# Whole-array score matmuls in place of four 32-column strips, in a three-stage attention kernel

## The chip, the cores and the metric

The kernel runs on one core of one Trainium2 chip, in one launch. The metric is device time in microseconds of that core, the median of several executions. One further execution is recorded by the hardware profiler; the durations below come from it.

## The reference

The input `x` is 16 images of 56x56 pixels with 32 channels in f32. Three blocks follow each other, each added to its input:

```python
x = x + _L0_conv_ref(_gn(x), ...)        # norm, attention in 7x7 windows (4 heads), norm, MLP 32-128-32
t = _to_tokens(x)                        # 16 images of 3136 tokens x 32
t = t + _L1_attn_ref(_ln_t(t), ...)      # full attention, one head of 32, over all 3136 tokens of an image
t = t + _L1_ffn_ref(_ln_t(t), ...)       # 16 experts, each takes its 8 best tokens of an image
```

The change is in the second block:

```python
q, k, v = x @ Wq + bq, x @ Wk + bk, x @ Wv + bv
scores = jnp.einsum('bqd,bkd->bqk', q, k) / jnp.sqrt(d)
attn = jax.nn.softmax(scores, axis=-1)
out = jnp.einsum('bqk,bkd->bqd', attn, v) + x
```

## The kernel before, in words

**Stages.** The first block works on 32 chunks of the images (a chunk is 7 pixel rows of 4 images). Its matmuls have many shapes: `L1565`, `L1569` and `L1561` use all 128 rows and columns of TensorE's array, `L1505` uses two strips of 64 columns side by side (its outputs begin at partitions 0 and 64), `L1526` four strips of 32, `L1542` two halves of 64 rows, `L1514` is a transpose on the whole array. An f32 matmul stands in the trace as two passes, a transpose as one. Then a short stage projects queries and keys (`L1775`) and transposes tokens (`L1784`), all on the whole array. The attention loop follows, image after image, then the experts.

**The attention of one image** has 3136 tokens in 25 tiles of 128 (the last has 64). Queries and keys are held as f16 high and low parts, stacked to 96 rows, with two copies of image buffers `q2` and `k2`.

- First scores (`produce`, `L1667`): queries as weights, keys as 448 moving columns; a unit is one query tile by one seventh of the keys, 175 units an image. DVE takes the maximum over each pair of units (`consume`, `L1269`), from four PSUM banks, two pairs deep. This runs 18 pairs ahead, so it belongs partly to the next image.
- Row maxima (`max_row`, `L1679`): four one-column matmuls put the negated maxima on partition 96; ACT copies them as row 97 of the queries (`L890`).
- Second scores (`second_scores`, `L1695`): keys as weights (97 rows), queries as 512 moving columns; one key tile by one chunk of queries. Six chunks have 512 queries, the last has 64: 150 units of 512 columns and 25 of 64 an image. ACT takes the exponentials (`L907`) from three PSUM banks, eight steps of `pk` deep.
- Key sums (`key_sums`, `L1713`; `L1718` for the last chunk): values as weights, 32 columns, four strips at once, one for each quarter of the 512 queries, f32, accumulated in one bank.
- At the end of a chunk ACT copies the sums (`L897`), PE multiplies them by the output weights (`out_values`, `L1728`), DVE divides (`L1288`, `L1291`) and POOL adds them to the tokens (`L638`).

**Order.** The program is written out by hand. An image has 25 turns: a turn is three steps of second scores (6 or 7 units, two key tiles or one a step) interleaved by a table with 3 or 4 pairs of first scores, and then the key sums of the turn before. Each engine has the same list of turns; semaphores `score1`, `ring`, `score2`, `exp` and `av` hand the banks over. The wait of a matmul stands on its weight load, and PE takes its instructions in this order.

**Strips.** In the kernel before, each matmul of first scores, second scores and output products is written as four matmuls of 32 columns of weights, each into its own 32 partitions of the same bank (two in the tile of 64), with the same moving columns; the semaphore is incremented by the last.

Of the kernel before, what the change touches and what calls it, by code (L numbers as in the profile page):

```python
# [32 lines left out]
T = 128  # L33
NT = -(-S // T)
TL = S - (NT - 1) * T
KN = 448
NK = S // KN
QC = 4 * T
# [62 lines left out]
def conv_attention_moe(nc, a, cst_d, out):  # L101

    ctx = ExitStack()
    with ctx:
        ctx.enter_context(nc.allow_non_contiguous_dma("small weights, token rows"))

        def sb(name, shape, dt=F32):
            return ctx.enter_context(nc.sbuf_tensor(name, shape, dt))

        def sem(name):  # L110
            return ctx.enter_context(nc.semaphore(name))
# [27 lines left out]
        wvo = sb("wvo", [128, C + 1])  # L139
# [15 lines left out]
        def carve(n, parts=128):  # L155
            v = arena[0:parts, at[0]:at[0] + n]
            at[0] += n
            assert at[0] <= ARENA
            return v
# [34 lines left out]
        q2 = [xpad[i][:, 0:(S + PAD) // 2].bitcast(F16) for i in range(2)]  # L194
        k2 = [xpad[i][:, S // 2:S + PAD // 2].bitcast(F16) for i in range(2)]
# [6 lines left out]
        ua = carve(T)  # L202
# [11 lines left out]
        wv4 = wsmall[:, :, :, :].rearrange("p k j c -> p (k j c)")[:, 0:4 * (C + 1)]  # L214
# [17 lines left out]
        ps = ctx.enter_context(nc.psum_tensor("ps", [128, 8, 512], F32))  # L232

        def cv(name, parts=128, at_=0):
# [31 lines left out]
        att = {n: sem("attn_" + n) for n in (  # L266
            "load0", "load1", "score1", "ring", "maxall", "mrow", "score2", "exp",
            "av", "acopy", "out", "rden", "o", "tok", "sum", "mean", "diff", "square", "ss", "var", "rstd", "xf")}
# [23 lines left out]
        def tile_rows(t):  # L292
            return T if t < NT - 1 else TL
# [4 lines left out]
        def chunk_cols(c):  # L298
            return min(QC, S - QC * c)
# [33 lines left out]
        for c in range(NQ):  # L333
            n = last_of[c] - first_of[c] + 1
# [21 lines left out]
        def pair_units(u):  # L356

            return range(2 * u, min(2 * u + 2, FP))
# [17 lines left out]
        MB = 4  # L376

        def turn(j, total, banks):

            m = j % banks  # L380
            return m, (j - banks + 1 if j >= banks else -((total - 1 - m) % banks))
# [11 lines left out]
        SB, AVB = 3, 3  # L393
# [17 lines left out]
        def place_of(w, last):  # L411

            return w - int(last and w > row_unit[NQ])
# [1022 lines left out]
        def _(pe):  # L1436
# [36 lines left out]
            for g in range(G):  # L1473
                for h in range(2):
                    r, to = slice(64 * h, 64 * h + 64), 64 * (1 - h)
# [182 lines left out]
            def produce(b, p, u, j, done):  # L1658

                if not (isinstance(done, int) and done <= 0):  # L1660
                    pe.wait_ge(att["ring"], done)
                if u == 0:
                    pe.wait_ge(att[f"load{p}"], b * 56 + 112 - 56 * p)
                for n in pair_units(u):
                    t, m = n // NK, n % NK
                    for r in range(0, tile_rows(t), 32):
                        last = pe.matmul(ps[r:r + 32, MB + 2 * (j % 2) + n % 2, 0:KN], q2[p][0:96, T * t + r:T * t + r + 32],  # L1667
                                         k2[p][0:96, KN * m:KN * m + KN], start=True, stop=True)
                last.then_inc(att["score1"], 1)

            def max_row(b, p, c, w, done=0):
# [11 lines left out]
            def second_scores(b, p, x, i, last_image):  # L1683

                c = steps2[x][0]
                if x == first_of[c] and i == 0:
                    pe.wait_ge(att["exp"], b * NUNIT + 2 + row_unit[c] if c else
                               1 if isinstance(b, int) and b == 0 else b * NUNIT + 2 + row_unit[NQ] - NUNIT)
                w, m, _, _, mine = units[x][i]
                bank, done = turn(place_of(w, last_image), 1 if isinstance(b, int) and b == 0 else NUNIT, SB)  # L1690
                if not (isinstance(b, int) and 1 + b * NUNIT + done <= 0):
                    pe.wait_ge(att["exp"], 1 + b * NUNIT + done)
                for t, at_ in mine:
                    for r in range(0, tile_rows(t), 32):
                        last = pe.matmul(ps[r:r + 32, bank, at_ % QC:at_ % QC + chunk_cols(c)],  # L1695
                                         k2[p][0:97, T * t + r:T * t + r + 32],
                                         q2[p][0:97, QC * c:QC * c + chunk_cols(c)], start=True, stop=True)
                last.then_inc(att["score2"], 1)

            def key_sums(b, p, x, last_image=False):  # L1700
# [21 lines left out]
            def out_values(b, c):  # L1722

                pe.wait_ge(att["acopy"], b * NQ + c + 1)
                n = min(chunk_cols(c), T)
                w = C + 1 if n < T else 4 * (C + 1)
                for r in range(0, n, 32):
                    last = pe.matmul(ps[r:r + 32, AVB, 0:w], ua[:, r:r + 32], wvo[:, :] if n < T else wv4,  # L1728
                                     start=True, stop=True)
                last.then_inc(att["out"], 1)  # L1730

            def image_steps(b, p, first=False, last=False):
                for k in range(NTURN):
                    mine = [(x, i) for x in turns[k] for i in range(len(units[x]))]
                    for place in range(scores_of[k] + 1):
                        if place == OUT_PLACE[scores_of[k]]:
                            for c, late in chunk_ended(k - 2):
                                if not (late and first):
                                    out_values(b - late, c)
                        for j, ahead, u in jobs_at(k, place, last):  # L1740
                            produce(b + ahead, (p + ahead) % 2, u, j, b * NJ + AHEAD + j - 1)
                        if place < scores_of[k]:
                            second_scores(b, p, *mine[place], last)
                    for i, x in enumerate(turns[k - 1]):
                        if k:
                            key_sums(b, p, x, last)
                        elif not first:
                            key_sums(b - 1, 1 - p, x)
                        if i == 0 and k in row_turn and not (last and row_turn[k] == NQ):
                            c = row_turn[k]  # L1750
                            bank, done = turn(row_unit[c], 1 if isinstance(b, int) and b == 0 else NUNIT, SB)
                            if c == NQ:
                                max_row(b + 1, 1 - p, 0, bank, 1 + b * NUNIT + done)
                            else:
                                max_row(b, p, c, bank, 1 + b * NUNIT + done)
# [45 lines left out]
            for u in range(AHEAD):  # L1801
                produce(0, 0, u, u, u - 1)
            max_row(0, 0, 0, 0)
            image_steps(0, 0, first=True)
            for i in range(B // 2 - 1):
                image_steps(i * 2 + 1, 1)
                image_steps(i * 2 + 2, 0)
            image_steps(B - 1, 1, last=True)
            out_values(B - 1, NQ - 2)
            for x in turns[-1]:  # L1810
                key_sums(B - 1, 1, x, True)
            out_values(B - 1, NQ - 1)


# [129 lines left out]
```

## Time and profile before

| | |
|---|---|
| median of 3 runs | 2738.97 us (2732.53 to 2741.71) |
| profiled execution | 2741.71 us, its span 2739.8 us |
| granted TensorE clock, mean | 0.97 |
| PE busy | 2590.0 us, 95% |
| DVE busy | 2273.3 us, 83% |
| ACT busy | 2037.5 us, 74% |
| instructions | 118778, of them 54353 matmuls |

The busy time of PE counts overlapping matmuls once, and their ends are modelled, so a busy PE need not be a PE at its peak. Starts of matmuls are recorded; the distance between starts tells what a unit costs. A timeline row merges instructions of one line that follow each other; its first number is the start of the first. "128*32" is rows times columns of the weights. A row of waits is the waiting engine and line, the one waited for, the sum in us, the times and the longest.

### The profile page before, as it was taken

The numbers are of one execution on the slowest core, as the hardware profiler recorded it, in microseconds if no ns is written. First come the engines' busy times: TensorE is split into PE (matmuls) and PEld (weight loads), VectorE is DVE, ScalarE is ACT, GpSimd is POOL, SyncE is SP. The second block draws the span as 40 slices with busy tenths as digits, with TensorE's granted clock in tenths as the row PEclk, the third lists the DMA queues.
The fourth block names the chain that finished last, engine by engine and source line by source line (L and its number), as shares of the span: only waits on it lengthen the run. The fifth ranks groups of instructions, "written<-read, shape, count | busy, mean of one in ns | idle before, by whom it ended". The sixth has DMA issues, their size and how long they took to land.

```text
span 2739.8 us, 118778 instructions
## 1 busy us (share of the span) xinstructions
PE 2590.0 (95%) x54353; PEld 1609.5 (59%) x54353; DVE 2273.3 (83%) x2944; ACT 2037.5 (74%) x3927; POOL 622.1 (23%) x506
## 2 busy tenths in 40 slices
PE   4799999999788999999999999999999999999987
PEld 3455555555343666666666666666666666666646
DVE  4799999999547888888888888888888888888843
ACT  4588888888743777777777777777777777777762
POOL 0466666666400101101101011011010110110100
PEclk7799999999887999999999999999999999999997
DMA  4000000000075010110100101101001011010003
GB/s 103 7 20 20 26 20 25 20 20 26 25 278 153 3 27 3 27 27 3 27 17 13 27 3 27 27 3 27 19 12 27 3 27 27 3 27 3 3 2 95
DMA packets 92807, 85.93 MB, mean 31 GB/s; under 512 B 61108, under 2 KB 82197, under 8 KB 91285
## 3 DMA queue, kind: packets, MB, share of 16 engines
q1 hardware_dynamic: 92085, 78.29, 10.8%
q8 instruction: 426, 6.98, 1.0%
q14 instruction: 72, 0.59, 0.1%
q10 hardware_dynamic: 224, 0.07, 0.0%
HBM read 39.60 MB, written 32.11 MB: 26 GB/s over the span
## 4 chain that ended last, share of the span: by engine, by line
PE 82%; DVE 8%; ACT 6%; issue 2%; SPq 1%; DMA 1%; POOL 0%; POOLq 0%; ACTq 0%; DVEq 0%
PE ps L1695 20%; PE ps L1667 19%; PE ps L1713 19%; PE ps L1495 3%; DVE arena L1157 3%; PE ps L1775 2%; PE ps L1514 2%; DVE arena L1269 2%; PE ps L1487 2%; PE ps L1505 2%; PE ps L1526 2%; ACT arena L741 1%; PE ps L1542 1%; ACT arena L907 1%; PE ps L1565 1%
## 5 line engine op out<-in xcount | busy, mean ns | idle before, releaser
L1269 DVE TENSOR_REDUCE arena<-ps 128x2 f32<-128x896 f32 (+1 forms) x1408 | 1452.5, 1077 | 217.2 <-PE ps L1667 216.7
L907 ACT ACTIVATE arena<-ps 128x512 f32<-128x512 f32 (+1 forms) x2464 | 1258.8, 604 | 305.4 <-PE ps L1695 304.1
L1695 PE MATMUL ps<-arena 97*32 97x512 f16 x10976 | 875.8, 356 | 5.7 <-ACT arena L907 1.8
L1667 PE MATMUL ps<-arena 96*32 96x448 f16 x10976 | 809.3, 357 | 12.6 <-DVE arena L1259 8.9
L1713 PE MATMUL ps<-arena 128*32 128x128 f32 x19200 | 623.8, 273 | 5.3 <-issue 5.2
L1713 PEld LDWEIGHTS ps<-arena 128*32 128x32 f32 x19200 | 544.5, 110 | 75.2 <-ACT arena L907 16.6
L1695 PEld LDWEIGHTS ps<-arena 97*32 97x32 f16 x10976 | 296.5, 95 | 328.5 <-ACT arena L907 192.5
L1667 PEld LDWEIGHTS ps<-arena 96*32 96x32 f16 x10976 | 269.6, 96 | 228.3 <-DVE arena L1269 101.2
L638 POOL TENSOR_TENSOR tok<-arena,tok 128x128 f32<-128x128 f32 (+1 forms) x112 | 48.1, 429 | 1430.1 <-DVE arena L1291 1430.1
L583 POOL TENSOR_TENSOR arena<-arena 113x784 f32<-113x784 f32 x128 | 192.7, 1505 | 157.1 <-DVE arena L1133 157.1
L578 POOL TENSOR_TENSOR arena<-arena 113x784 f32<-113x784 f32 x128 | 192.7, 1505 | 87.4 <-DVE arena L1122 87.4
L1514 PEld LDWEIGHTS ps<-cst,arena 113*128 113x128 f32 x1024 | 101.8, 143 | 57.0 <-issue 37.1
L1514 PE MATMUL ps<-cst,arena 113*128 113x113 f32 x1024 | 128.5, 269 | 5.2 <-POOL arena L583 3.2
L1495 PE MATMUL ps<-arena 64*49 64x196 f32 x2048 | 117.9, 339 | 12.2 <-DVE arena L1157 9.4
L1115 DVE TENSOR_TENSOR arena<-ps,relb 113x784 f32<-113x784 f32 x128 | 118.9, 929 | 11.4 <-PE ps L1495 11.4
L1122 DVE TENSOR_REDUCE arena<-arena 113x16 f32<-113x784 f32 x128 | 123.8, 967 | 3.4
L1130 DVE TENSOR_REDUCE arena<-arena 113x16 f32<-113x784 f32 x128 | 123.1, 961 | 1.8
L753 ACT ACTIVATE arena<-arena 113x784 f32<-113x784 f32 x128 | 109.7, 857 | 16.8 <-POOL arena L578 16.8
L1495 PEld LDWEIGHTS ps<-arena 64*49 64x49 f32 x2048 | 67.1, 121 | 57.9 <-issue 28.2
L1487 PE MATMUL ps<-arena,cst 64*64 64x392 f32 x384 | 85.2, 521 | 16.1 <-ACT arena L732 14.2
L890 ACT ACTIVATE arena<-ps 1x512 f16<-1x512 f32 (+1 forms) x112 | 60.1, 537 | 45.9 <-PE ps L1679 44.8
L1775 PE MATMUL ps<-arena,wqk 128*128 128x512 f32 (+1 forms) x112 | 74.9, 757 | 16.0 <-DMA arena<-res_scratch 16.0
(188 smaller groups left out, 2450.3 us busy)
## 6 DMA issues: line engine op xcount, KB each, us to landing
arena<-qk_scratch SPq DMA_DIRECT2D x96, 196.0 KB, 4.0
qk_scratch<-arena SPq DMA_DIRECT2D x16, 512.0 KB, 4.0
arena<-ximg SPq DMA_DIRECT2D x16, 400.0 KB, 7.3
arena<-in_x SPq DMA_DIRECT2D x4, 1568.0 KB, 12.9
xa_scratch<-arena SPq DMA_DIRECT2D x32, 196.0 KB, 1.9
res_scratch<-arena SPq DMA_DIRECT2D x32, 196.0 KB, 2.0
arena<-xa_scratch SPq DMA_DIRECT2D x4, 1568.0 KB, 7.9
arena<-res_scratch SPq DMA_DIRECT2D x4, 1568.0 KB, 11.2
```

The source lines that it names most:

```text
L578: pool.tensor_tensor(s3, s3, mx[0:113, u % 2, :].rearrange("p (m o) -> p m o", o=1) .broadcast_to([113, GB * NH, L]), ALU.subtract).then_i ...
L583: pool.tensor_tensor(pr[0:113, i, :].rearrange("p (m k) -> p m k", k=64)[:, :, 0:L], ex[0:113, i, :].rearrange("p (m k) -> p m k", k=L), m ...
L907: act.activation(pk[0:rows, x % DEPTH, QC * m:QC * m + n], ps[0:rows, w % SB, 0:n], ACT.Exp, scale=float(C) ** -0.5).then_inc(att["exp"], 1)
L1122: dve.tensor_reduce(mx[0:113, u % 2, :], sc[0:113, u % 2, :].rearrange("p (m k) -> p m k", k=L), AX_X, ALU.max)\
L1269: dve.tensor_reduce(mxp[0:rows, p, 2 * u:2 * u + k], ps[0:rows, at_:at_ + k, 0:KN], AX_X, ALU.max)\
L1487: last = pe.matmul(ps[r, ZB, 0:CT], cv("mean")[r, r], sq[r, :], start=True, stop=True)
L1495: last = pe.matmul(ps[64 * hf:64 * hf + L, k, NH * L * i:NH * L * (i + 1)], qz[64 * k:64 * k + 64, i, w], kz[64 * k:64 * k + 64, :, w], st ...
L1514: last = pe.transpose(ps[:, PT_ + k, 128 * n:128 * n + 113], pr[0:113, i, 128 * m:128 * m + 128], ident(113))
L1667: last = pe.matmul(ps[r:r + 32, MB + 2 * (j % 2) + n % 2, 0:KN], q2[p][0:96, T * t + r:T * t + r + 32], k2[p][0:96, KN * m:KN * m + KN], s ...
L1695: last = pe.matmul(ps[r:r + 32, bank, at_ % QC:at_ % QC + chunk_cols(c)], k2[p][0:97, T * t + r:T * t + r + 32], q2[p][0:97, QC * c:QC * c ...
L1713: last = pe.matmul(ps[C * g:C * (g + 1), AVB, 0:T], vf[p][:, t, :], pk[:, x % DEPTH, at_ + T * g:at_ + T * (g + 1)], start=(t == 0), stop= ...
L1775: pe.matmul(ps[:, j % 8, 0:w], wqk[:, i, :], by_rows(x, w) if i == 0 else x, start=True, stop=True)\
```

## The change

Each score unit becomes one matmul with 128 columns of weights into all 128 partitions, and each output product one matmul of 128 (64 in the seventh chunk). Key sums and row maxima stay in strips of 32. The last query and key tile is now 128 wide too: its upper 64 columns are padding, and the rows that they give are not read.

```diff
@@ produce
-                    for r in range(0, tile_rows(t), 32):
-                        last = pe.matmul(ps[r:r + 32, MB + 2 * (j % 2) + n % 2, 0:KN], q2[p][0:96, T * t + r:T * t + r + 32],
-                                         k2[p][0:96, KN * m:KN * m + KN], start=True, stop=True)
+                    last = pe.matmul(ps[:, MB + 2 * (j % 2) + n % 2, 0:KN], q2[p][0:96, T * t:T * t + T],
+                                     k2[p][0:96, KN * m:KN * m + KN], start=True, stop=True)
@@ second_scores
-                    for r in range(0, tile_rows(t), 32):
-                        last = pe.matmul(ps[r:r + 32, bank, at_ % QC:at_ % QC + chunk_cols(c)],
-                                         k2[p][0:97, T * t + r:T * t + r + 32],
-                                         q2[p][0:97, QC * c:QC * c + chunk_cols(c)], start=True, stop=True)
+                    last = pe.matmul(ps[:, bank, at_ % QC:at_ % QC + chunk_cols(c)], k2[p][0:97, T * t:T * t + T], q2[p][0:97, QC * c:QC * c + chunk_cols(c)],
+                                     start=True, stop=True)
@@ out_values
-                for r in range(0, n, 32):
-                    last = pe.matmul(ps[r:r + 32, AVB, 0:w], ua[:, r:r + 32], wvo[:, :] if n < T else wv4,
-                                     start=True, stop=True)
-                last.then_inc(att["out"], 1)
+                pe.matmul(ps[0:n, AVB, 0:w], ua[:, 0:n], wvo[:, :] if n < T else wv4, start=True, stop=True)\
+                  .then_inc(att["out"], 1)
```

On PE a turn stands in the program before as follows (`L1695` second scores, `L1713` key sums, `L1667` first scores; the size is the output's partitions by columns):

```order
L1695 MATMUL ps<-arena 32x512 x4
L1713 MATMUL ps<-arena 32x128 x24
L1667 MATMUL ps<-arena 32x448 x8
L1695 MATMUL ps<-arena 32x512 x8
L1667 MATMUL ps<-arena 32x448 x8
L1695 MATMUL ps<-arena 32x512 x8
L1667 MATMUL ps<-arena 32x448 x8
L1695 MATMUL ps<-arena 32x512 x8
L1667 MATMUL ps<-arena 32x448 x8
L1713 MATMUL ps<-arena 32x128 x24
```

and in the changed program, where the lines are `L1693`, `L1710` and `L1666`:

```order
L1693 MATMUL ps<-arena 128x512
L1710 MATMUL ps<-arena 32x128 x24
L1666 MATMUL ps<-arena 128x448 x2
L1693 MATMUL ps<-arena 128x512 x2
L1666 MATMUL ps<-arena 128x448 x2
L1693 MATMUL ps<-arena 128x512 x2
L1666 MATMUL ps<-arena 128x448 x2
L1693 MATMUL ps<-arena 128x512 x2
L1666 MATMUL ps<-arena 128x448 x2
L1710 MATMUL ps<-arena 32x128 x24
```

The order is the same; each unit is one instruction of 128 partitions, and the key sums between them keep their 24 instructions of 32.

Around the last chunk of an image, before (`L1718` short key sums, `L1728` output product):

```order
L1667 MATMUL ps<-arena 32x448 x8
L1718 MATMUL ps<-arena 32x64 x25
L1695 MATMUL ps<-arena 32x512 x4
L1667 MATMUL ps<-arena 32x448 x8
L1695 MATMUL ps<-arena 32x512 x8
L1728 MATMUL ps<-wvo,arena 32x33 x2
L1667 MATMUL ps<-arena 32x448 x8
```

and after, as `L1715` and `L1724`:

```order
L1666 MATMUL ps<-arena 128x448 x2
L1715 MATMUL ps<-arena 32x64 x25
L1693 MATMUL ps<-arena 128x512
L1666 MATMUL ps<-arena 128x448 x2
L1693 MATMUL ps<-arena 128x512 x2
L1724 MATMUL ps<-wvo,arena 64x33
L1666 MATMUL ps<-arena 128x448 x2
```

The short key sums are still in strips of 32, and the output product between two score units is one of 64 partitions. The programs of DVE, ACT and SP are the same, and POOL's is the same in the attention.

## Rows read from the trace of the kernel before

**Rows 1.** the page's busy time and 40 slices, engines and TensorE clock
```profile
PE 2590.0 (95%) x54353; PEld 1609.5 (59%) x54353; DVE 2273.3 (83%) x2944; ACT 2037.5 (74%) x3927; POOL 622.1 (23%) x506
...
PE   4799999999788999999999999999999999999987
...
PEclk7799999999887999999999999999999999999997
```

**Rows 2.** busy time by stretch, one image; the first row names the columns
```profile
core 0: us, PE busy (x) PEld busy (x) DVE busy (x) ACT busy (x) POOL busy (x), PEclk, DMA share, GB/s
...
1213.90:1323.70 109.80, 108.85 (x2704) 69.94 (x2701) 95.11 (x114) 84.30 (x169) 12.06 (x13) 1.00 0.09 18
```

**Rows 3.** PE timeline at 1213.89 and 1323.70 us: start, us, engine, line, shapes, count
```profile
1213.89 0.25 PE L1718 MATMUL ps<-arena 128*32 128x64 f32 x2
...
1323.70 0.25 PE L1718 MATMUL ps<-arena 128*32 128x64 f32 x2
```

**Rows 4.** the page: line, engine, out<-in, shapes, count | busy us, mean ns | idle
```profile
L1695 PE MATMUL ps<-arena 97*32 97x512 f16 x10976 | 875.8, 356 | 5.7 <-ACT arena L907 1.8
L1667 PE MATMUL ps<-arena 96*32 96x448 f16 x10976 | 809.3, 357 | 12.6 <-DVE arena L1259 8.9
L1713 PE MATMUL ps<-arena 128*32 128x128 f32 x19200 | 623.8, 273 | 5.3 <-issue 5.2
```

**Rows 5.** PE timeline, one turn: scores, key sums, scores
```profile
1501.06 0.56 PE L1667 MATMUL ps<-arena 96*32 96x448 f16 x8
1501.44 0.68 PE L1695 MATMUL ps<-arena 97*32 97x512 f16 x8
1502.00 0.56 PE L1667 MATMUL ps<-arena 96*32 96x448 f16 x8
1502.39 0.39 PE L1695 MATMUL ps<-arena 97*32 97x512 f16 x4
1502.61 1.70 PE L1713 MATMUL ps<-arena 128*32 128x128 f32 x56
1504.13 0.39 PE L1695 MATMUL ps<-arena 97*32 97x512 f16 x4
```

**Rows 6.** who waited for whom, all engines, 1200 to 2600 us
```profile
ACT arena L907 <- PE ps L1695: 242.9, 294, 2.1
DVE arena L1269 <- PE ps L1667: 175.1, 281, 2.1
PEld ps L1695 <- ACT arena L907: 149.7, 422, 1.0
...
PEld ps L1667 <- DVE arena L1269: 69.0, 295, 0.6
...
ACT arena L897 <- PE ps L1713: 58.2, 77, 1.3
```

**Rows 7.** PE timeline in the convolution stage, 599 to 603 us
```profile
599.16 0.93 PE L1565 MATMUL ps<-arena,wp 128*128 128x392 f32 x2
600.02 0.65 PE L1505 MATMUL ps<-wp,arena 128*49 128x128 f32 x8
600.59 0.93 PE L1569 MATMUL ps<-arena,wp 128*128 128x392 f32 x2
...
602.04 0.93 PE L1542 MATMUL ps<-arena,w1f 64*128 64x392 f32 x4
602.90 0.99 PE L1514 MATMUL ps<-cst,arena 113*128 113x113 f32 x8
```

**Rows 8.** PE timeline of the projections, 847 to 852 us
```profile
847.04 1.02 PE L1775 MATMUL ps<-arena,wqk 128*128 128x512 f32 x2
847.90 0.63 PE L1784 MATMUL ps<-cst,arena 128*128 128x128 f32 x4
```

**Rows 9.** PE timeline at 988 us: 64-column second scores in a row
```profile
988.16 0.75 PE L1695 MATMUL ps<-arena 97*32 97x64 f16 x64
988.72 1.36 PE L1667 MATMUL ps<-arena 96*32 96x448 f16 x16
```

## The prediction

> **What bounds the kernel now.** I read the page first, then busy time by stretch, the groups by line, the PE timeline of one turn, the table of waits, and last the timeline of other stages, where whole-array matmuls already stand beside narrow ones. PE is busy 95% of the span, at 9 in nearly every slice, and the changed lines are its three largest groups [rows 1, 4]. That could be a modelled number, since matmuls overlap, so it has to be compared with what PE streams. One image takes 109.8 us, from one `L1718` start to the next [rows 3]; in it DVE is busy 95.1 and ACT 84.3 us, at a granted clock of 1.00, the 2.4 GHz level [rows 2]. By the starts in [rows 5], two first-score units (eight 448-column matmuls) take 0.38 us, so 0.19 each; one second-score unit of four 512-column matmuls takes 0.22; the key sums' 56 records, fourteen sets of four, take 1.52, so 0.109 a set. The four matmuls of a unit thus run beside each other: a mean duration of 356 ns [rows 4] is latency, not cost. Per image there are 175 first-score units, 150 second-score units of 512 columns and 25 of 64, and 300 sets of key sums (19200 records / 16 images / 4). The 64-column unit takes 0.56 / 16 = 0.035 us [rows 9]. Streaming: 175 x 0.188 + 150 x 0.215 + 25 x 0.035 + 300 x 0.109 = 98.7, with the short key sums, the output products and what the row maxima cost in the open about 102 us. So PE streams 102 of 109.8 us, and stands still for 7 to 8, 0.3 a turn. PE is the bound; the rest are PE's own waits for ACT and DVE inside a turn.
>
> **What the change takes away.** Three of four score matmuls and their loads go. A unit still streams its 448 or 512 columns once: 512 columns at 2.4 per ns are 0.213 us, and the unit takes 0.22 already. So nothing comes off the streaming time. What a unit of four costs over its columns is 0.002 to 0.007 us. I take 0.003 for 325 units, less 0.9 us an image (0 to -1.5).
>
> **What it adds: a change of array shape at each border of a turn.** Before, scores, row maxima and key sums all use 32-column strips; scores to key sums 1502.39 to 1502.61, key sums to scores 1504.13, with no gap beyond the columns, and the next weights are loaded under the running matmul [rows 5]. After, scores use all 128 columns and key sums 32-column strips. Such borders stand in the convolution stage [rows 7]. `L1565` and `L1569` use the whole array, `L1505` two 64-column strips. `L1565` is two passes of 392 columns; a pass of 512 takes 0.43 us (two from 847.04 to 847.90, next to another whole-array line, no gap [rows 8]), so 392 take 0.33. From `L1565` to `L1505` are 0.86 us, 0.20 over two passes. From `L1505` to `L1569`, the other direction, are 0.57 for four sets of 128 columns at 0.109, 0.13 over. Both have a stop plus a weight load in the open, of 128 and of 49 columns. The difference, 0.07 for 79 columns, gives 0.0009 us a column of f32: loads of 0.11 and 0.04, and a stop of 0.09 in both. `L1542` to `L1514`, again a change of shape, has the same 0.86 for two passes [rows 7]. I take 0.095 for a change, in either direction.
> The trace agrees with the Trainium skill here: "TensorEngine Tiling (Array Packing)", section Tiling Modes, Key Properties, says that going to another tiling mode drains the engine, while changing only the tile does not.
>
> Counted in the order of the changed program: 25 turns an image, so 25 changes into the key sums and 25 back, and 2 around the 64-row output product of the seventh chunk: 52.
> - Stops: 52 x 0.095 = 4.9 us an image.
> - The first score weights of a turn now load in the open. The trace has no f16 load of 128 columns. A turn's restart after a wait, 1502.00 to 1502.39, is 0.01 longer than the same pair unstopped, 1501.06 to 1501.44 [rows 5], for 32 columns; four times that is 0.05, half the f32 load of 128 columns. Bounds 0.01 and 0.11. 25 x 0.05 = 1.3 (0.3 to 2.7).
> - The first key-sum weights, 32 columns f32, 0.03: 25 x 0.03 = 0.7.
> - Four strips start up to 0.02 apart, and the array waits for the last before it changes: 0.4 (0.2 to 0.5).
> - The 64-column second scores stream 0.027 us and take 0.035; behind loads of 0.05 they take 0.055: 25 x 0.02 = 0.5 (0 to 1.9 with 0.11).
> - Where a unit's load waits for ACT or DVE, the longer load follows the wait: 0.04 each. The waits are 422 + 295 in 12.8 images [rows 6], 56 an image; but ACT then still has other finished scores to work on, so only the last wait of a turn moves the key sums: 25 x 0.7 x 0.04 = 0.6 (0 to 2.3).
> - What the present waits can swallow. ACT waits for PE's second scores 294 times and for its key sums 77 times in about 320 turns, DVE for first scores 281 times [rows 6]: nearly every turn both stand idle until PE comes back from the key sums, and their chains start from there. PE's later waits in the turn are for those chains and move along with them. Only DVE's backlog in the turns where it did not idle can be used: -0.6 (0 to -3).
>
> The three output sets of strips that become one matmul are worth nothing: a 132-column product takes as long either way, inside the scores. Waits, semaphores and the work of the other engines are the same, as is everything outside the attention loop.
> Sum: 4.9 + 1.3 + 0.7 + 0.4 + 0.5 + 0.6 - 0.9 - 0.6 = 6.9 us an image, 16 images 110 us. The profiled execution took 2741.7 (span 2739.8); with 110 it is 2852, and from the median of the runs, 3 lower, 2849. I take 2850.
> By the Trainium skill, "TensorE: Matmul & The Clock Gate", Part 2, Weight-path perf modes, a non-f32 load of all 128 weights can use the fast load, about twice as quick; if that is on, the sum would be some 20 to 30 us lower. No row here shows such a load.
>
> **Rivals.**
> 1. The stops vanish in PE's waits. PE stands 7 to 8 us an image, as much as is added; if ACT and DVE were the real pace, the time would grow only by what is left, 0 to 3 us an image: 2740 to 2790. For it: DVE is busy 95 of 109.8 us. Against: ACT and DVE both idle at the start of nearly every turn [rows 6].
> 2. Faster. The stop might belong to f32 passes or to the lines in [rows 7], and not to a change from 128 to 32 columns in general, or be hidden by the reordering of loads. Then each unit saves what it has over its columns, 0.003 to 0.005, and its last strip's delay of 0.02 for ACT and DVE at a turn's start: 1.0 to 1.5 us an image, 2715 to 2725. It decides if the changes of shape cost under 0.03 us each. Against: both directions and three pairs of lines show the same 0.09.
> 3. Whole-array loads are not hidden at all. Then each of 350 units pays 0.05: 17 us an image, and with the stops 380 us: 3120. Against: `L1775` loads 128 columns before each pass, and two passes still take 0.86 us [rows 8].
> The Trainium skill speaks for this third one: the same TensorE page, Part 3, says that a load overlaps a running matmul only when its row group differs. The trace does not bear it out, as those loads all use the same 128 rows.
>
> **How the numbers follow.** Forecast 0.75, rival 1 0.10 (of it 0.04 within 0.3%), rival 2 0.06, rival 3 0.04, and 0.05 for the forecast's mechanism with loads near their upper bound. The low ends of all terms give 4.9 + 0.3 + 0.7 + 0.2 - 1.5 - 3.0 = 1.6 us an image (+26), the high ends 4.9 + 2.7 + 0.7 + 0.5 + 1.9 + 2.3 = 13 (+208). Not all fall together: I take 2795 to 2905. 0.3% is 8 us, about what a measurement of this kernel tells from none: faster 0.06, within 0.05, slower 0.89.
>
> **What would show it.** An image of 115 to 118 us; at each border the next line 0.09 to 0.10 us later than its predecessor's columns allow (0.31 from the last second score's start to the key sums, where 0.22 stand now), and the first interval behind the border longer by the weight load; the same DVE and ACT busy time, with more idle time waiting for PE; the score units 0.19 and 0.215 apart inside a turn. It is wrong if the borders show no gap (rival 2), if the gaps are there and the waits inside a turn shrink as much (rival 1), or if units inside a turn lie 0.24 and 0.27 apart (rival 3).

## The result, and the profile after

The changed kernel takes 2802.6 us (median of 4, 2801.5 to 2803.9) against 2740.2 before; the ratio is 1.0233, its 95% interval 1.0213 to 1.0254. It is 62 us slower where 110 were forecast. The page of the changed kernel, its busy time and the lines that answer to [rows 1, 4]:

```profile
PE 2660.3 (95%) x37393; PEld 1496.1 (53%) x37393; DVE 2274.3 (81%) x2944; ACT 2036.9 (73%) x3927; POOL 621.9 (22%) x506
...
L1693 PE MATMUL ps<-arena 97*128 97x512 f16 x2800 | 821.9, 356 | 3.8 <-ACT arena L907 1.2
L1666 PE MATMUL ps<-arena 96*128 96x448 f16 x2800 | 772.3, 358 | 11.3 <-DVE arena L1259 8.9
L1710 PE MATMUL ps<-arena 128*32 128x128 f32 x19200 | 625.4, 275 | 0.0
```

There are 17000 matmuls fewer than before, and the two score lines are busy 91 us less (875.8 + 809.3 before, 821.9 + 772.3 now), though PE as a whole is busy 70 us longer: busy time tells little here. DVE and ACT do the same work. One image, again between two starts of the short key sums (columns as in [rows 2]; first the stretch, then PE, PEld, DVE, ACT and POOL busy):

```profile
1221.97:1335.49 113.52, 113.35 (x1641) 63.18 (x1640) 95.22 (x114) 84.34 (x169) 12.09 (x13) 1.00 0.09 16
```

113.5 us where it was 109.8: 3.7 more, and 16 times that is 59, nearly the whole difference. (Images of the kernel before differ by up to 1 us, and this is one of the longer ones: over the twelve images from 1104.3 to 2416.3 us their mean is 109.3, in the changed kernel, from 1108.5 to 2469.0, it is 113.4.) DVE has 95.2 and ACT 84.3 us in it, as before. The PE timeline of one turn, which answers to [rows 5]:

```profile
1521.24 0.55 PE L1666 MATMUL ps<-arena 96*128 96x448 f16 x2
1521.63 0.38 PE L1693 MATMUL ps<-arena 97*128 97x512 f16 x1
1521.94 1.74 PE L1710 MATMUL ps<-arena 128*32 128x128 f32 x56
1523.61 0.39 PE L1693 MATMUL ps<-arena 97*128 97x512 f16 x1
1523.84 0.35 PE L1666 MATMUL ps<-arena 96*128 96x448 f16 x1
```

The last second score starts at 1521.63 and the key sums at 1521.94, 0.31 us later where 0.22 stood; the key sums' 56 records are followed by scores after 1.67 us instead of 1.52. The first unit behind the border takes 0.23 where a unit in the middle of a turn takes 0.22. Waits of 1200 to 2600 us, which answer to [rows 6]:

```profile
ACT arena L907 <- PE ps L1693: 271.9, 285, 1.4
DVE arena L1269 <- PE ps L1666: 219.0, 272, 1.2
PEld ps L1693 <- ACT arena L907: 150.8, 445, 0.5
...
PEld ps L1710 <- ACT arena L907: 107.9, 282, 0.4
...
PEld ps L1666 <- DVE arena L1269: 59.0, 296, 0.3
PEld ps L1693 <- issue: 29.3, 148, 0.2
```

PE's own waits for ACT and DVE inside the scores are about as many, and shorter at the longest: 0.5 and 0.3 us where 1.0 and 0.6 stood. ACT and DVE wait longer for PE, as idle engines do when PE is the bound. New is a wait for "issue": PE stands before a second score's weight load in 148 places although nothing that the profile shows holds it. These are borders of shape. So is nearly all of the row of `L1710`, 282 times before key sums, where the kernel before had 38 for `L1713`: the profile puts these to ACT, whose exponentials the key sums have to wait for. Below, halving ACT's work leaves the row as it is, 253 times in eleven images both ways, so ACT is not what holds PE there.

### The profile page after: what moved, and what is told of

Same layout as the page of the kernel before. It is cut to its first block, busy times and chain, and to the rows that moved or that the text cites. A ratio compares the mean times of both kernels' runs of the same rounds, so it can differ in the third digit from the quotient of the medians.

```text
span 2801.0 us, 84858 instructions
## 1 busy us (share of the span) xinstructions
PE 2660.3 (95%) x37393; PEld 1496.1 (53%) x37393; DVE 2274.3 (81%) x2944; ACT 2036.9 (73%) x3927; POOL 621.9 (22%) x506
## 3 DMA queue, kind: packets, MB, share of 16 engines
q8 instruction: 294, 4.82, 0.7%
## 4 chain that ended last, share of the span: by engine, by line
PE 85%; ACT 6%; DVE 5%; issue 1%; SPq 1%; DMA 1%; POOL 0%; POOLq 0%; ACTq 0%; DVEq 0%
PE ps L1710 21%; PE ps L1693 21%; PE ps L1666 20%; PE ps L1495 3%; DVE arena L1157 3%; PE ps L1770 2%; PE ps L1514 2%; PE ps L1487 2%; PE ps L1505 2%; PE ps L1526 2%; ACT arena L741 1%; PE ps L1542 1%; PE ps L1569 1%; PE ps L1565 1%; PE ps L1548 1%
## 5 line engine op out<-in xcount | busy, mean ns | idle before, releaser
L1693 PE MATMUL ps<-arena 97*128 97x512 f16 x2800 | 821.9, 356 | 3.8 <-ACT arena L907 1.2
L1666 PE MATMUL ps<-arena 96*128 96x448 f16 x2800 | 772.3, 358 | 11.3 <-DVE arena L1259 8.9
L1710 PE MATMUL ps<-arena 128*32 128x128 f32 x19200 | 625.4, 275 | 0.0
L1710 PEld LDWEIGHTS ps<-arena 128*32 128x32 f32 x19200 | 512.9, 110 | 140.8 <-ACT arena L907 138.9
L1693 PEld LDWEIGHTS ps<-arena 97*128 97x128 f16 x2800 | 245.7, 97 | 397.6 <-ACT arena L907 200.9
L1666 PEld LDWEIGHTS ps<-arena 96*128 96x128 f16 x2800 | 220.2, 98 | 267.6 <-DVE arena L1269 91.9
L890 ACT ACTIVATE arena<-ps 1x512 f16<-1x512 f32 (+1 forms) x112 | 60.1, 537 | 54.0 <-PE ps L1678 52.6
L897 ACT ACTIVATE arena<-ps 128x128 f32<-128x128 f32 (+1 forms) x112 | 30.2, 270 | 85.1 <-PE ps L1710 78.4
```

The lines of the kernel that those rows point to most:

```text
L1666: last = pe.matmul(ps[:, MB + 2 * (j % 2) + n % 2, 0:KN], q2[p][0:96, T * t:T * t + T], k2[p][0:96, KN * m:KN * m + KN], start=True, stop= ...
L1693: last = pe.matmul(ps[:, bank, at_ % QC:at_ % QC + chunk_cols(c)], k2[p][0:97, T * t:T * t + T], q2[p][0:97, QC * c:QC * c + chunk_cols(c) ...
L1710: last = pe.matmul(ps[C * g:C * (g + 1), AVB, 0:T], vf[p][:, t, :], pk[:, x % DEPTH, at_ + T * g:at_ + T * (g + 1)], start=(t == 0), stop= ...
```

## The experiments

All times are medians beside the kernel before on the same chip; it took 2738 to 2739 us there.

### Is it the border, or the wide matmul?

Three kernels have other numbers of borders. `e1_out_only` is the kernel before with this edit alone:

```diff
-                for r in range(0, n, 32):
-                    last = pe.matmul(ps[r:r + 32, AVB, 0:w], ua[:, r:r + 32], wvo[:, :] if n < T else wv4,
-                                     start=True, stop=True)
-                last.then_inc(att["out"], 1)
+                pe.matmul(ps[0:n, AVB, 0:w], ua[:, 0:n], wvo[:, :] if n < T else wv4, start=True, stop=True)\
+                  .then_inc(att["out"], 1)
```

> Only the output product becomes a whole-array matmul (seven an image); both scores stay in strips of 32, as in the kernel before. That makes 14 changes of shape an image in place of none. If each change of shape stops PE for 0.096 us, and the f32 weights of 128 columns then load in the open (0.11 six times): 14 x 0.096 + 0.65 + 0.2 = 2.2 us an image, 16 images 35 us, 2775 us; if PE's later waits for ACT in the same turn take half of it, 2757. If the stop belonged to the change of the score matmuls themselves and not to the border between shapes: 2740, no change.

Measured: 2754.4 us, ratio 1.005 (1.0032 to 1.0068), 16 us more: seven matmuls an image in place of 26 make the kernel slower. PE timeline around one of them:

```profile
1457.81 0.39 PE L1695 MATMUL ps<-arena 97*32 97x512 f16 x4
1458.13 0.49 PE L1727 MATMUL ps<-wsmall,arena 128*128 128x132 f32 x2
1458.55 0.40 PE L1695 MATMUL ps<-arena 97*32 97x512 f16 x4
```

From the last second score to the output product are 0.32 us instead of 0.22, and from the product, two passes of 132 columns (0.22), to the next score 0.42, with its weight load and the second stop in the open. That is 0.3 us for a pair of borders, 2 us an image or 34 in all, of which 16 arrive at the end. Where the rest goes is shown further down.

`e2_first_only` makes the first scores whole and leaves the second in strips; against the kernel before:

```diff
-                    for r in range(0, tile_rows(t), 32):
-                        last = pe.matmul(ps[r:r + 32, MB + 2 * (j % 2) + n % 2, 0:KN], q2[p][0:96, T * t + r:T * t + r + 32],
-                                         k2[p][0:96, KN * m:KN * m + KN], start=True, stop=True)
+                    last = pe.matmul(ps[:, MB + 2 * (j % 2) + n % 2, 0:KN], q2[p][0:96, T * t:T * t + T],
+                                     k2[p][0:96, KN * m:KN * m + KN], start=True, stop=True)
```

> Only the first scores become whole-array; the second scores between them stay in strips. 172 changes of shape an image in place of the changed kernel's 52, with the same streaming and fewer matmuls than before. Price by border: 172 x 0.096 + 86 x 0.033 (load and skew) = 19.3 us an image, less up to 7 that PE's present waits can take: 12 to 19, so 2935 to 3050 us. If the loss came from the wide weights or from the number of whole-array matmuls, it would be about half of the changed kernel's loss: 2770.

Measured: 2946.8 us, ratio 1.0754 (1.0736 to 1.0773), 208 us more. It is the kernel with most borders and not the one with most wide matmuls that loses most. Its timeline:

```profile
1501.13 0.55 PE L1666 MATMUL ps<-arena 96*128 96x448 f16 x2
1501.61 0.62 PE L1694 MATMUL ps<-arena 97*32 97x512 f16 x8
...
1502.21 0.55 PE L1666 MATMUL ps<-arena 96*128 96x448 f16 x2
1502.70 0.61 PE L1694 MATMUL ps<-arena 97*32 97x512 f16 x8
```

Two first scores (0.37 of columns) and then the next line after 0.48 and 0.49: 0.1 at the border, each time. Both lines are f16 here, so the stop comes with the shape and not with the change from f16 to f32. 172 borders an image cost 13 us net, 0.076 each.

`e3_out_strips` is the changed kernel with the old output products:

```diff
-                pe.matmul(ps[0:n, AVB, 0:w], ua[:, 0:n], wvo[:, :] if n < T else wv4, start=True, stop=True)\
-                  .then_inc(att["out"], 1)
+                for r in range(0, n, 32):
+                    last = pe.matmul(ps[r:r + 32, AVB, 0:w], ua[:, r:r + 32], wvo[:, :] if n < T else wv4,
+                                     start=True, stop=True)
+                last.then_inc(att["out"], 1)
```

> The changed kernel with the output products put back into strips: 64 changes of shape an image in place of 52, all other matmuls as in the changed kernel. By border: 12 x 0.096 + 6 x 0.02 = 1.3 us an image, 20 us in all, 2822; with half of it taken by waits 2812. If only the borders to the key sums count: 2802.

Measured: 2821.4 us, 19 us over the changed kernel: 12 borders an image more, 1.2 us, with next to nothing off. In all three the time grows with the number of changes of shape, by 0.07 to 0.1 us for each; what differs is how much of the 0.1 the waits behind it take.

### What does the weight load of 128 f16 columns cost?

The forecast put 0.05 us on it. `e4_96_columns` loads fewer columns:

```diff
-                    last = pe.matmul(ps[:, MB + 2 * (j % 2) + n % 2, 0:KN], q2[p][0:96, T * t:T * t + T],
+                    last = pe.matmul(ps[0:96, MB + 2 * (j % 2) + n % 2, 0:KN], q2[p][0:96, T * t:T * t + 96],
```

and the same in the second scores.

> The changed kernel with 96 instead of 128 weight columns in both score matmuls (the last 32 rows of each score tile are not computed, old values are used there); array shape, borders, moving columns and instruction count are the same. In the changed kernel a unit of 64 columns lies 0.028 us behind the last and a restarted pair is only 0.012 longer, so the load of 128 f16 columns takes at most 0.013. Theory 1, a fast load that needs all 128 columns: 96 columns then take 0.04, the 64-column units lie 0.040 apart, first units behind a border 0.027 later: 25 x 0.012 + 25 x 0.027 + 17 x 0.027 = 1.4 us an image, 2825 us. Theory 2, any f16 load is that short: 64-column units stay at 0.028 or below, 2802 us.

Measured: 2826.4 us, 24 us more than with 128 columns; 23 were expected. The 64-column second scores show the load, since they stream only 0.027 us. The changed kernel, then the one with 96 columns:

```profile
988.39 0.64 PE L1693 MATMUL ps<-arena 97*128 97x64 f16 x16
988.86 0.92 PE L1666 MATMUL ps<-arena 96*128 96x448 f16 x4
```

```profile
988.83 0.91 PE L1693 MATMUL ps<-arena 97*96 97x64 f16 x16
989.57 0.94 PE L1666 MATMUL ps<-arena 96*96 96x448 f16 x4
```

Sixteen units take 0.47 us with 128 columns, 0.029 each, and 0.74 with 96, 0.046 each. Fewer weights load more slowly. The load of 96 sets the distance there, up to 0.046; the load of all 128 is hidden within 0.029, and the first unit behind a stop takes 0.23 where others take 0.22 (1523.61 to 1523.84 above), so it costs 0.013 or so.
The Trainium skill, "TensorE: Matmul & The Clock Gate", Part 2, Weight-path perf modes, says that the fast load needs 128 weights and a type other than f32. The runs agree for the 128 columns of f16, and show a larger gain than its "~2× (measured)": 0.013 for 128 columns against 0.04 for 96.

### Do the waits take part of the price?

In two kernels ACT's exponentials and DVE's first maxima read only half the columns, so the other half of the scores is left out; PE's work is the same. The edits, in either kernel:

```diff
-                            act.activation(pk[0:rows, x % DEPTH, QC * m:QC * m + n], ps[0:rows, w % SB, 0:n], ACT.Exp,
+                            act.activation(pk[0:rows, x % DEPTH, QC * m:QC * m + n // 2], ps[0:rows, w % SB, 0:n // 2], ACT.Exp,
-                dve.tensor_reduce(mxp[0:rows, p, 2 * u:2 * u + k], ps[0:rows, at_:at_ + k, 0:KN], AX_X, ALU.max)\
+                dve.tensor_reduce(mxp[0:rows, p, 2 * u:2 * u + k], ps[0:rows, at_:at_ + k, 0:KN // 2], AX_X, ALU.max)\
```

> The kernel before with half the columns in the exponentials of ACT and in the first maxima of DVE (the other half of the scores is not read), so that neither holds PE up. PE's 7 to 8 us of waiting an image should go, at the same stream: 2740 - 16 x 7 = 2628 us. If PE's standing time were its own overhead per matmul and not waits: 2740.

> The changed kernel with the same halves left out. With no waits to fall into, the whole price of the borders shows: 52 x 0.096 + 0.3 (f16 load) + 0.7 (f32 load) + 0.4 (skew) less 0.2 (64-column units) and 0.7 (units of four) = 5.5 us an image, 88 us above the run with the same halves left out of the kernel before, against 62 between the two full kernels. If the waits take nothing, and the loss was smaller than forecast only because the terms are smaller, the difference stays near 62.

Measured: 2628.6 us and 2731.4 us. One image of each, the kernel before first (columns as in [rows 2]):

```profile
1390.96:1493.68 102.72, 102.65 (x2702) 78.99 (x2697) 59.77 (x114) 57.92 (x169) 12.13 (x13) 1.00 0.10 19
```

```profile
1423.44:1532.62 109.18, 109.18 (x1640) 65.54 (x1639) 60.01 (x113) 58.02 (x169) 12.03 (x12) 1.00 0.09 17
```

102.7 us is about what PE streams, as counted in the prediction. The kernel before had 6 to 7 us of waits an image. With nearly all of them gone the borders cost 103 us, 6.4 an image, where 88 were expected; with them, 62. So 40 us, two fifths of the price, fall into time in which PE stood anyway. I call this part the rebate.

Whose waits? In two more only DVE's maxima are halved (the second pair of lines of that edit alone).

> The kernel before with half the columns in DVE's first maxima alone; ACT's exponentials stay whole. PE's waits for DVE go, those for ACT stay. Halving both took 6.9 us an image off (2740 to 2629). If PE's stalls are ACT's alone, almost nothing comes off here (2730); if DVE's, most of it (2650). By the counts of waits (365 for ACT with 129.5 us, 252 for DVE with 58.7 us in eleven images) I expect a third: 2705.

> The changed kernel with the same half of DVE's maxima left out. The two full kernels are 62 us apart, the two with ACT and DVE both halved 103 us: 41 us of the borders' price fall into waits. If they fall into waits for DVE, this run is 95 to 103 us above the one with the same half left out of the kernel before; if into waits for ACT, 62 to 70.

Measured: 2694.1 (2705 were expected) and 2782.7 us, 89 us apart, which lies between the two forecasts of 95 to 103 and 62 to 70. With DVE's waits gone, 26 of the 40 us no longer hide; the remaining 14 are left to waits for ACT. DVE's share was larger than the table of waits suggested: 43 us came off the kernel before, and in it PE waits longer for ACT than it did (149.7 before [rows 6]; none for DVE is left among the long ones):

```profile
DVE arena L1269 <- PE ps L1667: 579.0, 881, 2.7
...
PEld ps L1695 <- ACT arena L907: 187.0, 590, 0.8
```

The waits are no two heaps that add up: take one away, and part of it is waited for at the other engine.

### Where the rebate is taken

An ordinary turn, PE timeline, before and after:

```profile
1455.41 0.43 PE L1695 MATMUL ps<-arena 97*32 97x512 f16 x4
...
1458.02 1.48 PE L1713 MATMUL ps<-arena 128*32 128x128 f32 x48
1459.33 0.39 PE L1695 MATMUL ps<-arena 97*32 97x512 f16 x4
```

```profile
1472.88 0.39 PE L1693 MATMUL ps<-arena 97*128 97x512 f16 x1
...
1475.54 1.52 PE L1710 MATMUL ps<-arena 128*32 128x128 f32 x48
1476.99 0.39 PE L1693 MATMUL ps<-arena 97*128 97x512 f16 x1
```

Scores 2.61 us before and 2.66 after, key sums 1.31 and 1.45. Now a turn with an output product in it, where the key sums begin a new chunk and have to wait for DVE's division (the `o` semaphore) besides:

```profile
1468.40 0.55 PE L1667 MATMUL ps<-arena 96*32 96x448 f16 x8
...
1471.15 0.56 PE L1667 MATMUL ps<-arena 96*32 96x448 f16 x8
1471.66 1.52 PE L1713 MATMUL ps<-arena 128*32 128x128 f32 x48
1472.96 0.42 PE L1695 MATMUL ps<-arena 97*32 97x512 f16 x2
```

```profile
1486.42 0.55 PE L1666 MATMUL ps<-arena 96*128 96x448 f16 x2
...
1489.66 1.52 PE L1710 MATMUL ps<-arena 128*32 128x128 f32 x48
1491.11 0.39 PE L1693 MATMUL ps<-arena 97*128 97x512 f16 x1
```

Key sums 1.30 and 1.45 again, but the scores 3.26 and 3.24. In the kernel before, the last two first scores start at 1471.15 and stream until about 1471.53; the key sums start at 1471.66, so PE already stood 0.1 us for that wait. The stop lies on top of it and costs nothing. The forecast's argument was that a wait inside a turn moves along with the turn's start. That is true of a wait whose cause starts with the turn. It isn't of one that stands at the border itself: there the stop and the wait run together.

The traces show how far this goes. Take an image's turns one by one, each from the last key-sum matmul of one block to that of the next, as a mean over images. `e1_out_only` adds the same 0.3 us at each of its six 128-column products. Two of these turns, inside the image, end in a second score and become 0.31 longer, the whole price. Three have a wait before the key sums as above, and become only 0.07 to 0.09 longer. These sizes fit the two kinds of wait: the first stop delays the product, and with it DVE's division, so it moves the key sums; what comes behind the product is swallowed. Turns without a product, away from the image's ends, keep their length to 0.01.

The changed kernel's price can be taken apart in the same way, turn by turn: what a turn costs more in the pair with half the work, less what it costs more in the full pair. Over eleven images that is 2.0 us an image (the times of the whole kernels give 2.5). The four turns with a product that end in first scores have 0.6 of it, the turn type shown above. Apart from an image's first turn (0.3), the turns that end in a second score and have no row maxima have none. The largest part, 0.9, lies in five turns whose key sums hold row maxima; one of them takes 5.19 us before and after, though it takes 4.40 and 4.81 in the pair with half the work. Which wait swallows it there I did not take apart, so this part of the cause stays open.

Instruction supply is a small help of another kind. PE's key sums before and after, over 12 images each:

```profile
L1713 PE MATMUL ps<-arena 128*32 128x128 f32 x14400 | 467.7, 273 | 4.3 <-issue 4.3
```

```profile
L1710 PE MATMUL ps<-arena 128*32 128x128 f32 x14400 | 469.2, 275 | 0.0
```

In the kernel before, 4.3 us of PE's idle time end with nothing but "issue"; in the changed one none. Fewer instructions are fetched (4.82 MB instead of 6.98 in the page's instruction queue). No run tests it alone. It lowers the price by up to 0.4 us an image, but it is no part of the 40 us: the pair with half the work has the same two sizes of program.

### A version that beats both

If the borders are dear and the waits real, the remedy is the opposite: stay in strips, where key sums and scores can alternate freely, and break the block of key sums that lets ACT and DVE run dry. `e7_spread_strips` is the kernel before with

```diff
+                    early = [] if chunk_ended(k - 2) else turns[k - 1][:-1]
+                    if k in row_turn:
+                        early = early[:1]
...
+                        if place % 2 and place // 2 < len(early):
+                            key_sums(b, p, early[place // 2], last)
-                    for i, x in enumerate(turns[k - 1]):
+                    for i, x in enumerate(turns[k - 1][len(early):]):
```

> The kernel before (all in strips) with the key sums of a turn no longer in one block at its end: in the 18 turns an image without an output product, all but the last step's key sums stand between the second scores (one step's only where row maxima follow). Same matmuls, no change of shape anywhere. If PE waits inside a turn because scores come faster than ACT and DVE clear them, and these idle during the block, spreading it removes most of both: 18 / 25 x 7 = 5 us an image, 80 us, 2660 (2640 to 2700). If ACT or DVE is the pace: no change, 2740; slower if the key sums then wait for exponentials.

Measured: 2711.9 us, ratio 0.9905 (0.9888 to 0.9921), 27 us faster than the kernel before. A spread turn on PE:

```profile
1445.11 0.43 PE L1695 MATMUL ps<-arena 97*32 97x512 f16 x4
1445.33 0.59 PE L1667 MATMUL ps<-arena 96*32 96x448 f16 x8
1445.71 0.43 PE L1695 MATMUL ps<-arena 97*32 97x512 f16 x4
1445.92 0.65 PE L1713 MATMUL ps<-arena 128*32 128x128 f32 x16
1446.36 0.43 PE L1695 MATMUL ps<-arena 97*32 97x512 f16 x4
```

Scores 0.22, two first scores 0.38, one step of key sums 0.44, and no gap. But only a third of the expected gain came. Its waits:

```profile
ACT arena L907 <- PE ps L1695: 192.7, 365, 2.0
...
PEld ps L1695 <- ACT arena L907: 50.3, 156, 0.6
PEld ps L1667 <- DVE arena L1269: 35.9, 126, 0.4
PEld ps L1695 <- ACT arena L890: 33.7, 72, 0.9
```

The time for ACT's scores fell from 149.7 to 50.3 us and for DVE from 69.0 to 35.9; 33.7 us came for the copy of the row maxima (`L890`), which two steps of key sums used to cover. `e11_spread_keep_rows` leaves the seven turns with row maxima alone:

```diff
-                    early = [] if chunk_ended(k - 2) else turns[k - 1][:-1]
-                    if k in row_turn:
-                        early = early[:1]
+                    early = [] if chunk_ended(k - 2) or k in row_turn else turns[k - 1][:-1]
```

> The spread key sums in strips, but not in the seven turns an image with row maxima: there the block stays whole, with the maxima behind its first step. In the first spread version PE waited 40 us in eleven images for ACT's copy of the row maxima, 3.6 us an image, where the kernel before waited 0.2. If that ate the gain, this run is faster than 2712: 16 x (3.4 - 1.5 for seven turns no longer spread) = 30 us, 2682. If the spreading itself is worth only its 27 us, losing seven turns of it makes it slower: 2722.

Measured: 2709.7 us, ratio 0.9896 (0.988 to 0.9913), no clear difference from 2711.9, and neither of the expected 2682 and 2722. The row maxima's wait goes, and the waits of the unspread turns come back:

```profile
PEld ps L1667 <- DVE arena L1269: 83.9, 230, 0.7
...
PEld ps L1695 <- ACT arena L907: 62.2, 198, 0.8
```

The same spreading, the edit of `e7_spread_strips`, in the changed kernel is `e8_spread_whole`:

> The changed kernel with the same spreading: 112 changes of shape an image in place of 52. Price by border: 60 x 0.096 + 30 x 0.06 = 7.6 us an image more, less 2 to 4 that PE's remaining waits give back: 2860 to 2895 us, while the same spreading in strips makes the kernel faster. If the border costs nothing it gains the same 80 us: 2720.

Measured: 2885.0 us, 82 us over the changed kernel, where in strips it gained 27. Sixty more borders an image, 5.1 us net, 0.086 each. The whole-array matmul does not only cost its borders, it forbids the order that would be better.

## Why the prediction was right, and where it was not

The direction held, and so did the mechanism of the added cost, a stop at every change of shape. The time lies in the range, 8 us above its low end. The size was forecast 1.8 times too large, and three terms are the cause; errors of opposite sign hid part of it. (In the forecast's own sum, 25 x 0.7 x 0.04 is 0.7 and not 0.6.)

- **Nothing comes off the streaming time**: right. Two first scores take 0.38 us in both kernels.
- **Stops, 4.9 us an image**: right. 0.09 to 0.1 at each border; with 0.096, 5.0.
- **f32 load and skew, 1.1**: right. The key block grows by 0.14 = 0.096 + 0.045, 1.1 an image.
- **First f16 load, 1.3; longer restarts, 0.6; 64-column units, 0.5**: too large. The load is 0.013 and not 0.05, so these are 0.3, 0 and -0.15 (0.029 instead of 0.035 a unit). Scaling the 32-column load by columns was the wrong step; the rule of the Trainium skill on the fast load stood beside it, with 20 to 30 us less, and the runs took its side.
- **Units of four, -0.9**: not there. Two first scores take 0.38 us and a second score 0.22 in both kernels, so one wide matmul costs as much over its columns as four narrow ones. The pair of kernels with half the work is 6.4 apart, and the terms above make 5.0 + 0.3 + 1.1 - 0.15 = 6.25; single images of `e5_before_light` differ by 2 us, so the agreement is no proof of its last digit.
- **What the waits swallow, -0.6**: too small. It is 40 us / 16 = 2.5. The step that failed is that nearly all of PE's waits move along with the turn's start. Rival 1, given 0.10, was two fifths true.

Together 6.25 - 2.5 = 3.8 us an image, 60 us; 62 were measured. The errors partly cancelled: the load terms were 2.2 too high, the credit for fewer instructions 0.9 too generous, and the waits 1.9 too poor.

Rival 2 (the borders cost nothing) is excluded by the 0.31 and 1.67 us of the turn and by `e2_first_only`. Rival 3 (loads not hidden) is excluded by units 0.22 and 0.19 apart inside a turn. Of the signs named ahead, "an image of 115 to 118" failed, and the first interval behind the border was longer by 0.01 only; the gaps at the borders, the spacing inside a turn and the idle time of ACT and DVE were seen. Of what would have spoken for rival 1, gaps there and waits shrinking as much, two fifths came true.

## What to carry to other kernels

Count the places where neighbouring TensorE matmuls use another partition of the array before making one of them wider: each cost about 0.1 us here, plus the next weight load in the open, and four strips side by side were no slower than one whole-array matmul of the same columns. Where PE is the bound and still waits, ask whether a wait stands at the place of the added cost, where both run together, or behind it, where it moves along. And if strips cost nothing to mix, mix them: key sums spread between the scores took 27 us off this kernel in strips, and added 82 to the one with whole-array scores.

## What the runs showed of the hardware

- A change between whole array and strips of 32 stops PE for about 0.096 us in either direction (0.31 from a second score's start, 0.213 of it columns); the rows with strips of 64 give 0.09 [rows 7]. With its load it is 0.124 on average (103 us over 832 changes).
- 128 f16 weight columns load faster than 96: about 0.013 against 0.04 us, or 24 us of this kernel.
- Halving DVE's costliest operation alone made the kernel 43 us faster, although DVE idles at the start of nearly every turn.
